# Plain sums on VectorE, bias and attention terms in one matmul, and 22 products per body from body 18

### What does this kernel compute?

```python
mask = (seq != 0).astype(jnp.float32)
item_emb = emb_table[seq]                       # 1024 x 200 items of 128 floats
u = (item_emb @ s_w + s_b).reshape(b, s, K, HIDDEN).transpose(0, 2, 1, 3)   # K = 4 capsules
capsule_b = jnp.zeros((b, K, s))
for _ in range(3):
    capsule_b = jnp.where(mask[:, None, :] == 0, -10000.0, capsule_b)
    c = jax.nn.softmax(capsule_b, axis=1)
    v = squash(jnp.einsum('bks,bksd->bkd', c, u))
    capsule_b = capsule_b + jnp.einsum('bksd,bkd->bks', u, v)
att = jnp.einsum('bd,bkd->bk', emb_table[seq[:, -1]], v)
final = jnp.einsum('bk,bkd->bd', jax.nn.softmax(att, axis=-1), v)
score = final @ emb_table.T                     # 1024 x 100000
```

### What does the change do?

The plain sum of a group's embeddings leaves TensorE: VectorE adds up the transposed embeddings in SBUF instead, six reductions of 4 tiles and one of the last tile for each group, the last two of them inside the body that uses the sums. The transposed embeddings are kept tile by tile. The bias terms of the logits and the attention products are laid into one tile and summed over the partitions by one matmul with ones of 192 columns; the matmuls with `bias_sb`, `to_quad` and `to_24` go, and VectorE picks the bias terms out afterwards. VectorE does `attend` behind `shares`. The bodies 18 to 21 and 26 to 65 hold 22 products, 10 to 17 and 22 to 25 still 19, so that 1196 products lie in bodies and 404 behind them. The table of passes is laid anew (441 loads of a table piece instead of 408), with a ring of 10 pieces instead of 9.

```diff
-RING, STAGES = 9, 8
-FIRST_SCORE = 10
-FILL = (1, 2, 2, 8, 2, 4)
+RING, STAGES = 10, 8
+
+GAPS = 6
+FILLS = (
+    (10, (3, 2, 2, 8, 1, 3)),
+    (18, (3, 2, 2, 8, 2, 5)),
+    (22, (3, 2, 2, 8, 1, 3)),
+    (26, (3, 2, 2, 8, 2, 5)),
...
 PASSES = (
     ((0,), 0, 76),
     ((0, 1), 76, 100),
-    ((1,), 0, 28),
-    ((1, 2), 28, 76),
-    ((2, 3), 0, 28),
-    ((2, 3), 76, 100),
-    ((3, 4), 28, 76),
-    ((4, 5), 0, 4),
-    ((4, 5, 6), 4, 28),
-    ((4, 5, 6), 76, 80),
-    ((4, 5, 6, 7), 80, 100),
-    ((5, 6, 7), 28, 76),
-    ((6, 7), 0, 4),
-    ((7,), 4, 28),
-    ((7,), 76, 80),
+    ((1,), 0, 34),
+    ((1, 2), 34, 76),
+    ((2,), 0, 4),
+    ((2, 3), 4, 34),
+    ((2, 3), 76, 90),
+    ((2, 3, 4), 90, 100),
+    ((3, 4), 0, 4),
+    ((3, 4), 34, 59),
+    ((3, 4, 5), 59, 76),
+    ((4, 5), 4, 23),
+    ((5, 6), 0, 4),
+    ((5, 6), 34, 59),
+    ((5, 6), 90, 100),
+    ((4, 5, 6), 23, 26),
+    ((4, 5, 6, 7), 26, 34),
+    ((4, 5, 6, 7), 76, 90),
+    ((6, 7), 4, 23),
+    ((6, 7), 59, 76),
+    ((7,), 0, 4),
+    ((7,), 23, 26),
+    ((7,), 34, 59),
+    ((7,), 90, 100),
...
+def gaps_of(i):
+
+    return next((gaps for first, gaps in reversed(FILLS) if i >= first), (0,) * GAPS)
+
+
+START_OF_BODY = [0]
+for body_of_start in range(BODIES):
+    START_OF_BODY.append(START_OF_BODY[-1] + sum(gaps_of(body_of_start)))
+IN_BODIES = START_OF_BODY[-1]
...
-            def plain_sums(i):
-
-                b = i % EMBS
-                for c in range(CHUNKS):
-                    pe.wait_ge(gathered[b][c], 16 * len(chunk_tiles(c)) * (i // EMBS + 1))
-                for n in range(RUN):
-                    for r in range(4):
-                        nc.tensor.matmul(sums_out[32 * r:32 * r + 4, LANE0:LANE0 + HID], quarter,
-                                         emb[b][:, RUN * r + n, 0:HID], start=(n == 0), stop=False,
-                                         skip_group_check=True)
-                for r in range(4):
-                    done = nc.tensor.matmul(sums_out[32 * r:32 * r + 4, LANE0:LANE0 + HID], quarter24[:, r, :],
-                                            emb[b][:, LAST_TILE, 0:HID], start=False, stop=True, skip_group_check=True)
-                return done
...
             def body(i):
-                first = True
-                if lane0(i):
-                    done, first = plain_sums(i), False
                 if lane2(i):
-                    done, first = weighted_sums(i, 1, first), False
+                    done = weighted_sums(i, 1, True)
                     if i - 2 + EMBS < NG:
                         done.then_inc(freed, 1)
                 if lane1(i):
-                    done = weighted_sums(i, 0, first)
-                done.then_inc(sums_done, 1)
+                    done = weighted_sums(i, 0, not lane2(i))
+                if i >= 1:
+                    done.then_inc(sums_done, 1)
                 gap(i, 0)
                 if i >= 1:
                     front(i, FRONT_LATE)
 
-                pe.wait_ge(sums_ready, i + 1)
-                nc.tensor.transpose(turned[:, 0:P], sums[:, 0:P], ident)
-                nc.tensor.transpose(turned[:, P:2 * P], sums[:, LANE0:LANE0 + P], ident).then_inc(turned_done, 1)
+                if i >= 1:
+                    pe.wait_ge(sums_ready, i)
...
+                    nc.tensor.transpose(turned, sums[:, 0:P], ident).then_inc(turned_done, 1)
...
-                    done = nc.tensor.matmul(row_out, v_sb[i % 2][:, 0:2, :, :].rearrange("p y k x -> p (y k x)"), bias_sb[:, :], start=True, stop=True)
-                if lane2(i):
-                    pe.wait_ge(prod_ready, i - 1)
-                    done = nc.tensor.matmul(att_out, ones[:, :], att[:, :, :], start=True, stop=True)
-                done.then_inc(rows_done, 1)
+                pe.wait_ge(terms_ready, i + 1)
+                nc.tensor.matmul(terms_out, ones[:, :], terms[:, :], start=True, stop=True).then_inc(terms_done, 1)
...
-                    pe.wait_ge(bm_ready, i + 1)
-                    nc.tensor.matmul(beta_out[:, 0:4, :], to_quad, bm[:, 0:4, :], start=True, stop=False,
-                                     skip_group_check=True)
-                    nc.tensor.matmul(beta_out[:, 4, :], to_24, bm[:, 4, :], start=False, stop=True,
-                                     skip_group_check=True).then_inc(beta_done, 1)
...
             def take_sums(i):
-                dve.wait_ge(sums_done, i + 1)
-                nc.vector.tensor_copy(sums[:, :], sums_out).then_inc(sums_ready, 1)
-                dve.wait_ge(sums_ready, i + 1)
-                step(nc.vector.tensor_scalar(spots[:, 1:3, :, :], pick[:, 1:3, :, :], sums[:, ONES:ONES + 1], None, ALU.mult))
-                dve.wait_ge(turned_done, i + 1)
-                by_lane = turned[:, 0:P].rearrange("p (r y j k) -> p y k j r", r=4, y=2, j=QUADS)
-                for y in range(2):
-                    nc.vector.tensor_copy(pooled[:, 1 + y, :, :].rearrange("p k (j r) -> p k j r", r=4),
-                                          by_lane[:, y, :, :, :])
-                plain = turned[:, P:2 * P].rearrange("p (r q) -> p q r", r=4)[:, 0:QUADS, :]
-                nc.vector.tensor_copy(pooled[:, 0, :, :].rearrange("p k (j r) -> p k j r", r=4),
-                                      plain.unsqueeze(1).to_broadcast([P, K, QUADS, 4])).then_inc(pooled_ready, 1)
+                if i >= 1:
+                    dve.wait_ge(sums_done, i)
+                    nc.vector.tensor_copy(sums[:, :], sums_out).then_inc(sums_ready, 1)
+                    dve.wait_ge(sums_ready, i)
+                    step(nc.vector.tensor_scalar(spots[:, 1:3, :, :], pick[:, 1:3, :, :], sums[:, ONES:ONES + 1], None,
+                                                 ALU.mult))
+                if lane0(i) and i >= 1:
+                    plain_chunk(i, FRONT_LATE)
+                if i >= 1:
+                    dve.wait_ge(turned_done, i)
+                    by_lane = turned.rearrange("p (r y j k) -> p y k j r", r=4, y=2, j=QUADS)
+                    for y in range(2):
+                        done = nc.vector.tensor_copy(pooled[:, 1 + y, :, :].rearrange("p k (j r) -> p k j r", r=4),
+                                                     by_lane[:, y, :, :, :])
+                if lane0(i):
+                    if i >= 1:
+                        plain_chunk(i, FRONT_LATE + 1)
+                    step(nc.vector.tensor_reduce(plain_runs[:, :].rearrange("p (j r) -> p r j", r=4),
+                                                 plain[:, :].rearrange("p (r n j) -> p r j n", r=4, j=QUADS), AX.X, ALU.add))
+                    step(tt(plain_sum[:, :], plain_runs[:, :], plain24[:, :], ALU.add))
+                    done = nc.vector.tensor_scalar(pooled[:, 0, :, :], plain_sum[:, :].unsqueeze(1).to_broadcast([P, K, LX]),
+                                                   1.0 / K, None, ALU.mult)
+                done.then_inc(pooled_ready, 1)
+
+            def plain_chunk(f, c):
+
+                dve.wait_ge(et_copied, CHUNKS * f + c + 1)
+                t = chunk_tiles(c)
+                rows = emb_t[f % EMB_TS][:, t[0]:t[-1] + 1, :].rearrange("p t n -> p (t n)")
+                if c < CHUNKS - 1:
+                    step(nc.vector.tensor_reduce(plain[:, QUADS * t[0]:QUADS * (t[-1] + 1)],
+                                                 rows.rearrange("p (t q) -> p t q", q=QROWS), AX.X, ALU.add))
+                else:
+                    step(nc.vector.tensor_reduce(plain24[:, :], rows.rearrange("p (x q) -> p x q", q=8), AX.X, ALU.add))
...
+                dve.wait_ge(v_ready, i + 1)
                 if lane2(i):
                     dve.wait_ge(last_taken, i - 1)
-                    tt(att[:, :, :], v[:, 2, :, :], last_t[(i - 2) % LASTS][:, :].unsqueeze(1)
-                       .to_broadcast([P, K, GROUP]), ALU.mult).then_inc(prod_ready, 1)
+                    tt(terms[:, SK * LX:K * XS].rearrange("p (k x) -> p k x", k=K), v[:, 2, :, :],
+                       last_t[(i - 2) % LASTS][:, :].unsqueeze(1).to_broadcast([P, K, GROUP]), ALU.mult)
+                tt(terms[:, 0:SK * LX].rearrange("p (y k x) -> p y k x", y=2, k=K), v[:, 0:2, :, :],
+                   bias_sb[:, :].unsqueeze(1).unsqueeze(3).to_broadcast([P, 2, K, LX]), ALU.mult).then_inc(terms_ready, 1)
...
-                    tt(bm[:, :, :].rearrange("p r (y k) -> p (r y) k", y=2),
-                       row_out.unsqueeze(1).to_broadcast([P, 10, K]), spread.rearrange("p r y k -> p (r y) k"), ALU.mult)\
-                        .then_inc(bm_ready, 1)
+
+                    step(tt(own_quad[:, :, :, :].rearrange("p r c j -> p c j r"), bias_out,
+                            blk.unsqueeze(1).unsqueeze(3).to_broadcast([P, SK, QUADS, 4]), ALU.mult))
+                    step(nc.vector.tensor_reduce(beta[:, 0:4, :].rearrange("p r c -> p (r c)"),
+                                                 own_quad[:, :, :, :].rearrange("p r c j -> p (r c) j"), AX.X, ALU.add))
```

(114 more changed lines are left out.)

### What does the profiler show before the change?

The page is one execution under the profiler, slowest core; times in us unless marked ns, Lnnn a source line. Parts: engine busy times, 40 slices in busy tenths (PEclk is TensorE's granted clock), DMA queues, the critical chain, the costliest instruction groups (busy, mean ns, idle before and its releaser), DMA issues.

```text
span 2630.9 us, 55857 instructions
## 1 busy us (share of the span) xinstructions
PE 2436.2 (93%) x22634; PEld 1396.9 (53%) x22634; DVE 1037.2 (39%) x3272; ACT 1185.0 (45%) x2242; POOL 1527.1 (58%) x1609
## 2 busy tenths in 40 slices
PE   3666689999999999999999999999999999999997
PEld 2455455555666666566665666566666533333332
DVE  2445544455555454444444445554554500000000
ACT  1111134444444444444444444444454466666664
POOL 7777777777777777777777777777775000000000
PEclk8777789999999999999999999999999999999999
DMA  4222259998889888788787888888877699999999
GB/s 146 53 54 54 54 204 351 359 356 316 292 302 361 311 288 285 273 285 275 273 284 272 279 277 290 287 291 294 285 257 247 219 354 343 345 367 369 364 370 396
DMA packets 226415, 728.85 MB, mean 277 GB/s; under 512 B 45296, under 2 KB 45424, under 8 KB 226160
## 3 DMA queue, kind: packets, MB, share of 16 engines
q1 hardware_dynamic: 174960, 620.32, 64.3%
q0 software_dynamic: 51200, 104.96, 13.8%
HBM read 315.50 MB, written 409.60 MB: 276 GB/s over the span
## 4 chain that ended last, share of the span: by engine, by line
PE 82%; POOL 12%; issue 5%; DMA 1%; DVE 0%; ACT 0%; SPq 0%; ACTq 0%
PE sc_ps L345 53%; POOL emb L330 12%; PE et_ps L361 6%; PE a_ps L386 6%; PE l_ps L402 6%; PE a_ps L371 3%; PE a_ps L447 2%; PE a_ps L459 2%; PE a_ps L390 1%; PE a_ps L444 1%; PE b_ps L476 1%; PE b_ps L453 1%; DMA tab<-table_t 1%; PE b_ps L465 1%; PE a_ps L375 0%
## 5 line engine op out<-in xcount | busy, mean ns | idle before, releaser
L330 POOL DMA_INDIRECT emb<-table,idx x1600 | 1526.2, 954 | 488.8 <-issue 487.4
L345 PE MATMUL sc_ps<-tab,final_t 128*128 128x500 f32 x3200 | 1525.5, 601 | 6.8 <-DMA tab<-table_t 3.3
L505 ACT ACTIVATE stage<-sc_ps 128x500 f32<-128x500 f32 x1600 | 937.9, 586 | 931.2 <-PE sc_ps L345 919.6
L345 PEld LDWEIGHTS sc_ps<-tab,final_t 128*128 128x128 f32 x3200 | 526.8, 189 | 659.6 <-ACT stage L505 398.3
L521 ACT ACTIVATE emb_t<-et_ps 128x512 f32<-128x512 f32 (+1 forms) x448 | 243.0, 548 | 367.5 <-PE et_ps L361 367.5
L361 PEld LDWEIGHTS et_ps<-const,emb 128*128 128x128 f32 x1600 | 196.1, 144 | 207.1 <-issue 184.9
L361 PE MATMUL et_ps<-const,emb 128*128 128x128 f32 x1600 | 256.2, 281 | 46.7 <-DMA emb<-table,idx 28.8
L386 PE MATMUL a_ps<-emb,cpad 128*32 128x129 f32 x6144 | 204.4, 278 | 20.6 <-issue 19.5
L402 PE MATMUL l_ps<-emb_t,q_pads 128*8 128x192 f32 x4096 | 205.5, 344 | 0.0
L386 PEld LDWEIGHTS a_ps<-emb,cpad 128*32 128x32 f32 x6144 | 178.9, 112 | 29.8 <-issue 26.2
L583 DVE COPY sums<-a_ps 128x260 f32<-128x260 f32 x66 | 28.3, 428 | 379.9 <-PE a_ps L390 331.6
(11 more groups left out here) (80 smaller groups left out, 1414.2 us busy)
## 6 DMA issues: line engine op xcount, KB each, us to landing
scores<-stage SPq DMA_DIRECT2D x800, 500.0 KB
tab<-table_t SPq DMA_DIRECT2D x408, 500.0 KB
emb<-table,idx POOLq DMA_INDIRECT x1600
idx<-index SPq DMA_DIRECT2D x1, 787.5 KB, 5.1
const<-consts SPq DMA_DIRECT2D x1, 330.0 KB, 5.3
w_sb<-w SPq DMA_DIRECT2D x1, 256.0 KB, 5.7
wt_sb<-w_t SPq DMA_DIRECT2D x1, 256.0 KB, 5.9
brow<-bias_rows SPq DMA_DIRECT2D x1, 64.0 KB, 5.4
```

Of the source, the lines that this page charges most:

```text
L330: pool.indirect_dma_start(emb[b][:, t, 0:HID], None, table, bass.IndirectOffsetOnAxis(ap=idx[:, f, t:t + 1], axis=0),).then_inc(gathered[b ...
L345: nc.tensor.matmul(sc_ps[n % 2][:, 0:COLS], final_t[:, m * P:(m + 1) * P], tab[u % RING][:, c * COLS:(c + 1) * COLS], start=True, stop=Tru ...
L505: nc.scalar.activation(stage[store % STAGES][:, c * COLS:(c + 1) * COLS], sc_ps[n % 2][:, 0:COLS], ACT.Copy).then_inc(copied, 1)
```

### What were the times without the change?

| what | value |
| --- | --- |
| time, median of 3 runs | 2617.99 us (2617.63 to 2619.06) |
| the profiled execution: own time, span | 2632.7 us, 2630.9 us |
| TensorE (PE) matmul busy | 2436.2 us (93%) |
| VectorE (DVE) busy | 1037.2 us (39%) |
| ScalarE (ACT) busy | 1185.0 us (45%) |
| GpSimd (POOL) busy | 1527.1 us (58%) |
| DMA over the span | 728.85 MB, 277 GB/s |
| chain that ended last | PE 82%, POOL 12%, issue 5%, DMA 1% |

### What happened to the run time?

Change in run time: +2.2%.

The changed kernel takes 2678.39 us (median of 4 runs, 2678.1 to 2679.81) against 2618.52 us before: ratio 1.022, 95% interval 1.0199 to 1.0241. The profiled execution of the changed kernel has a span of 2678.0 us, 47.1 us more than before; the one before had come out 14 us above its median, so the loss is read from the medians: 59.9 us.

A forecast was written before the change was run, and what follows sets the result against it. The prediction took TensorE to bound the kernel from body 10 on, with GpSimd close behind. From 2618 us it took off 27 us saved in the bodies and added 10 us for products behind them: about 2601 us, range 2530 to 2645.

The forecast's parts named there:

- TensorE sets the pace from body 10 on, GpSimd close behind: Bodies from 10: TensorE busy 325.9 of 330 us between 1320 and 1650 us; 25 GpSimd gathers with issue take 31.5 us.
- 2.3 us a body of small matmuls go, 124 us, and the issue gaps shrink by 0.3 us a body: TensorE, bodies 10 to 63: plain sum 1.5 us and small matmuls 0.8 us less per body; issue gaps 0.3 us less.
- A new wait of 2.1 us for the pooled vectors: In each body, four VectorE steps of about 260 ns follow ScalarE's last-tile copy, so the matmul starts 2.1 us later.
- So of 2.6 us saved a body about 0.5 us stays, 27 us in all: Net gain in the bodies: 2.6 us saved on TensorE against the later matmul start leaves 0.5 us each, 27 us.
- The products behind the bodies give back some 10 us: After the last body: products run with DMA at 0.97 of its time and fetch more table each, costing some 10 us.
- The strongest way to slower: the wait grows to 3 us because VectorE falls behind, 2656 us: In bodies: VectorE's new reductions delay pooled vectors to 3 us, no issue gap closes, 54 x 0.7 us more; slower overall 0.31.
- If the wait were hidden, near 2500 us: Whole kernel: with TensorE's wait for the pooled vectors in the bodies hidden, the time would be near 2500 us.

### Why was the prediction wrong?

The forecast was 2601 us, with a range from 2530 to 2645 us and a chance of 0.31 for slower; the measured time is 2678.4 us, 60 us slower than before. The main cause of the slowdown is one wait and what it does to the clock. The sum of the embeddings now ends in four small VectorE steps behind the copy of a group's last tile, and that tile is transposed directly ahead of the matmul that needs the sum. TensorE, which sets the pace, stands idle for 2.0 us in each body, and behind two thirds of these waits (32 of 48 between 330 and 2000 us) its granted clock falls to 0.50 (1.2 GHz) for 3 to 7 us. With the wait's place filled by idle matmuls alone the kernel took 2597.5 us, with the late tiles alone moved forward 2501.9 us, against 2678.4 us as changed: about 81 us of clock and 96 us of wait.

- *TensorE sets the pace from body 10 on, GpSimd close behind.* Right. As changed, GpSimd even began to wait for buffers (131.0 us between 700 and 2000 us), and with the tiles moved forward it ran at its full rate again and set the pace itself, 31.4 us a body, close to the 31.5 us that the forecast gave as its floor.
- *2.3 us a body of small matmuls go, 124 us, and the issue gaps shrink by 0.3 us a body.* Borne out as a whole; the 2.3 us were not measured by themselves. TensorE's idle time for issue between 700 and 2000 us went from 19.8 us over 41 bodies to 2.0 us over 37, 0.4 us a body. The last body's matmul with ones stood at 2110.7 us before and at 2269.6 us after, 159 us later with 131 products more ahead of it, about 120 us at 0.92 us each. The 39 us that remain are close to 108 of wait (54 of 2.0 us) + 81 of clock - 124 - 23 of issue = 42 us.
- *A new wait of 2.1 us for the pooled vectors.* Right in place and size: 74.0 us over 37 bodies, 2.0 us.
- *So of 2.6 us saved a body about 0.5 us stays, 27 us in all.* This is the step that failed. It priced the wait by its length alone. The matmuls behind it were taken at the duration that they had before (0.99 us for the eight that follow), while at the lower clock they took up to 1.78 us and two products 3.67 us instead of 1.91 us. The missing term, put at nothing, is about 81 us, three times the 27 us that should have stayed; with the clock held by filler matmuls and the wait's length left in, the time was 2597.5 us, beside the 2601 us forecast.
- *The products behind the bodies give back some 10 us.* Near: from the last body's matmul with ones to the end 542 products took 520.2 us before and 411 took 408.4 us after, 0.960 and 0.994 us each, 14 us.
- *The strongest way to slower: the wait grows to 3 us because VectorE falls behind, 2656 us.* That time lay above the range's own upper end and leaves out the 10 us of the products behind the bodies. Slower was right, this way was not: the longest wait was 2.2 us, and VectorE was no bottleneck, since with the same work and the tiles moved forward TensorE had no wait for the pooled vectors at all.
- *If the wait were hidden, near 2500 us.* Right: 2501.9 us.

The Trainium skill ("TensorE: Matmul & The Clock Gate", section "A second HAM failure mode: psum-queue depth-cycling") describes a kernel in which TensorE idles for very short times between groups of matmuls, often enough that its clock goes back and forth between its two levels. The trace of this case agrees, with longer but rarer stretches: 2.0 us once a body, and a granted clock of 0.95 between 330 and 2000 us, against 1.00 with the same stretches filled.

### What carries over to other kernels?

When work moves from the engine that sets the pace to another, look at where its last input is made: here one tile, transposed directly ahead of its use, turned a gain of 117 us (2501.9 against 2618.5) into a loss of 60 us. Price a new TensorE wait twice, by its length and by what the matmuls behind it cost at the lower clock, and check the granted clock in windows of 1 us behind it. Filling a wait with useless matmuls is a cheap test that tells the two prices apart; moving the producer forward removes both.

### What did the runs show of the hardware?

An idle stretch of about 2 us in an engine that was otherwise busy for over 30 us was enough to bring the granted clock down, but not each time. Between 330 and 2000 us the clock fell behind 32 of 48 waits as changed and stayed down for 3 to 7 us; with 19 products a body the waits were nearly as long (1.9 us on average), and it fell behind 25 of 51. Length alone does not decide: the clock fell behind a wait of 1.85 us at 357 us, and it stayed at 1.00 behind one of 2.19 us at 922 us (in rows of windows the third number from the right is the granted clock):

```profile
922.01 0.59 PE L442 MATMUL a_ps<-spots,brow 128*128 128x192 f32 x2 [2.19 <-DVE pooled L590]
...
923.00:924.00 1.00, 1.00 (x6) 0.71 (x6) 0.50 (x2) 0.00 (x0) 0.84 (x1) 1.00 0.37 118
```

The kernel before had such falls too, behind idle stretches in which TensorE waited only for issue. Of its nine stretches of over 1 us between 700 and 2000 us, the clock fell behind four (1.99 to 2.72 us) and stayed at 1.00 behind five (1.04 to 1.83 us). Here is one of each kind:

```profile
1055.61 1.19 PE L386 MATMUL a_ps<-emb,cpad 128*32 128x129 f32 x36 [2.72 <-issue]
...
1057.00:1058.00 1.00, 1.00 (x7) 0.50 (x2) 0.66 (x2) 0.00 (x0) 0.77 (x1) 0.50 0.28 66
```

```profile
1317.81 0.53 PE L386 MATMUL a_ps<-emb,cpad 128*32 128x129 f32 x11 [1.76 <-issue]
```

They came four times in 41 bodies and cost little: the share of the clock that was not granted is 6.8 us from 356 to 2300 us there. Changed, the kernel had such a stretch in every body. What decides whether the clock falls was not tried.
